# First layer's scaled rows in two fp32r parts instead of three bf16, its input loaded first, the big weights split later, three scalings in eleven on GpSimd

**Profile.** One profiled execution on the slowest core, in us unless ns is written; L12 is line 12 of the kernel. 1 busy time (PEld: TensorE's weight loads), 2 busy tenths in 40 slices (PEclk: granted clock), 3 DMA queues, 4 the chain that ended last, 5 costly groups with the idle time before them and its releaser, 6 DMA issues. The chain is left out here.

```text
span 1264.3 us, 16912 instructions
## 1 busy us (share of the span) xinstructions
PE 1095.0 (87%) x5161; PEld 795.6 (63%) x5178; DVE 819.4 (65%) x1825; ACT 630.7 (50%) x1196; POOL 244.0 (19%) x661
## 2 busy tenths in 40 slices
PE   4561799999999999999999965589999996789898
PEld 3450456666666666666666643367777774578886
DVE  7999346677666776666776666563333353789983
ACT  1444345665566665566655643223343442346574
POOL 1345001110111110111100100130000013565741
PEclk9555799999999999999999996799999998789998
DMA  3223311111111111111111010200000000102222
GB/s 148 69 81 112 114 54 54 46 43 43 57 43 43 43 47 52 52 43 48 44 43 57 1 42 1 87 1 1 1 1 3 1 1 24 47 20 66 60 69 59
DMA packets 56549, 57.38 MB, mean 45 GB/s; under 512 B 14118, under 2 KB 48530, under 8 KB 55954
## 3 DMA queue, kind: packets, MB, share of 16 engines
q1 hardware_dynamic: 55634, 56.18, 14.7%
q10 hardware_dynamic: 832, 0.20, 0.1%
HBM read 36.23 MB, written 11.53 MB: 38 GB/s over the span
## 5 line engine op out<-in xcount | busy, mean ns | idle before, releaser
L805 PE MATMUL bank<-A,wc 128*128 128x512 f32 x1536 | 432.0, 430 | 0.0
L805 PEld LDWEIGHTS bank<-A,wc 128*128 128x128 f32 x1536 | 295.1, 192 | 63.9 <-ACT sq L488 11.7
L648 DVE SCALAR_TENSOR_TENSOR A<-bank,A 128x512 fp32r<-128x512 f32 x256 | 171.7, 682 | 145.7 <-ACT A L475 145.2
L475 ACT ACTIVATE A<-bank 128x512 fp32r<-128x512 f32 x256 | 149.7, 598 | 129.7 <-PE bank L789 126.8
L1183 PE MATMUL bank<-Z,W 128*128 128x512 f32 x768 | 183.4, 395 | 9.1 <-DVE Z L1146 5.8
L1183 PEld LDWEIGHTS bank<-Z,W 128*128 128x128 f32 x768 | 146.0, 191 | 42.6 <-DVE Z L1146 6.5
L1109 ACT ACTIVATE Z<-bank,cols 128x512 f32<-128x512 f32 x128 | 88.1, 690 | 156.3 <-PE bank L1183 155.9
L827 PE MATMUL bank<-A,wc 128*128 128x512 f32 x576 | 161.7, 432 | 2.9 <-DVE A L679 2.9
L486 ACT ACTIVATE Y<-bank,bc 128x512 f32<-128x512 f32 x112 | 76.8, 686 | 126.5 <-PE bank L805 88.4
L789 PE MATMUL bank<-R,W 108*128 108x512 bf16 x256 | 100.7, 396 | 41.6 <-DMA R<-scratch 32.5
L827 PEld LDWEIGHTS bank<-A,wc 128*128 128x128 f32 x576 | 111.7, 196 | 26.6 <-DVE A L679 5.5
(11 more groups left out here) (151 smaller groups left out, 1411.7 us busy)
## 6 DMA issues: line engine op xcount, KB each, us to landing
R<-scratch SPq DMA_DIRECT2D x192, 144.0 KB
scratch<-S SPq DMA_DIRECT2D x44, 192.0 KB, 2.1
GW<-wx SPq DMA_DIRECT2D x64, 129.0 KB, 2.2
xs<-in_xpad SPq DMA_DIRECT2D x1, 2562.5 KB, 11.6
wx<-in_wr SPq DMA_DIRECT2D x1, 2064.0 KB
out<-O SPq DMA_DIRECT2D x16, 128.0 KB, 2.0
wraw<-in_wconv SPq DMA_DIRECT2D x1, 1024.0 KB, 5.4
R<-in_mlp SPq DMA_DIRECT2D x1, 1024.0 KB, 5.2
```

The lines of the kernel that those rows point to most:

```text
L475: nc.scalar.activation(A0[:, slot, 0, r, 1:T1 + 1], P0[r % 2][:, :], ACT.Relu).then_inc(h0_high, 1)
L648: nc.vector.scalar_tensor_tensor(A0[:, slot, 1, r, 1:T1 + 1], P0[r % 2][:, :], 0.0, A0[:, slot, 0, r, 1:T1 + 1].bitcast(F32), ALU.max, ALU ...
L805: mm = nc.tensor.matmul(CONV[s % 2][:, :], wc[:, w, tap, :], A0[:, s % 2, x, r, o:o + T1], start=(n == 0), stop=(n == 23))
```

**Old kernel.**

| what | us |
|---|---|
| time, median of 3 runs | 1267.99 |
| the profiled execution: its time, its span | 1266.06, 1264.3 |
| TensorE busy in the span | 1095.0 (87%) |
| VectorE, ScalarE, GpSimd busy | 819.4, 630.7, 244.0 |
| splitting of the big weights on VectorE (lines 564 to 569), start and end | 7.19 to 15.58 |
| last subtraction of the scaling on GpSimd (line 392), end | 126.92 |
| issue of the first read of the scratch rows | 129.12 |

**Task.**

```python
def _cnorm(x, g, b):
    m = jnp.mean(x, axis=1, keepdims=True)
    v = jnp.var(x, axis=1, keepdims=True, ddof=1)
    return (x - m) * jax.lax.rsqrt(v + EPS) * g[None, :, None] + b[None, :, None]

h = jax.nn.relu(_cnorm(_conv(x, conv0_w, conv0_b, 5, 3), n0_w, n0_b))   # 10 taps, 1 -> 128 channels, stride 5
h = jax.nn.relu(_cnorm(_conv(h, conv1_w, conv1_b, 4, 2), n1_w, n1_b))   # 8 taps, 128 -> 128
h = jax.nn.relu(_cnorm(_conv(h, conv2_w, conv2_b, 2, 1), n2_w, n2_b))   # 4 taps
h = jax.nn.relu(_cnorm(_conv(h, conv3_w, conv3_b, 2, 1), n3_w, n3_b))   # 4 taps
...                                   # MLP, pooling, norm 4, attention, experts
```

**Modification.**

- The scaled product is kept in two parts of fp32r (4 bytes each): ScalarE writes the rounded part, GpSimd subtracts it from the product. `rest` and `middle` are gone.
- Of the eleven scalings of a chunk, those of taps 2, 5 and 8 are done by GpSimd, two taps ahead of its own subtraction.
- The first layer contracts 35 rows instead of 108: eleven rounded rows, eleven remainders, the eleven rounded ones again (for the weights' remainder), and two rows of ones for the bias of the norm, set once in SBUF.
- The scratch rows are read by two DMAs a clip, issued by GpSimd into two slots, instead of three DMAs issued by SyncE into four slots.
- TensorE turns the samples from where they were loaded; GpSimd's copies to a staging tile are gone, and the loops over pairs are written out.
- The samples are loaded ahead of the big weights, and the split of the big weights stands behind the statistics on VectorE.

```diff
+POOL_TAPS = (2, 5, 8)
 ...
-            S = sb("S", [P, SR, 3, CH], BF16, st)
+            S = sb("S", [P, SR, 2, CH], F32R, st)
 ...
-        scratch = nc.dram_tensor("scratch", (ROWS, B * T0), BF16, kind="Internal").ap()
+        scratch = nc.dram_tensor("scratch", (2 * NTAP, B * T0), F32, kind="Internal").ap()
 ...
         def _(sp):
-            sp.dma_start(wraw[:, :, :], a["wconv"]).then_inc(w_in, 16)
+            sp.dma_start(c0[:, :], a["c0"]).then_inc(c0_in, 16)
 ...
+            sp.dma_start(wraw[:, :, :], a["wconv"]).then_inc(w_in, 16)
 ...
         def _(pool):
-            def stage(i):
-                for d in range(2):
-                    waits_behind(pool, x_in, 16, (turned, i * 2 + (d - 1)))
-                    nc.gpsimd.tensor_copy(xst[:, d, 0:W + 5], xs[:, bass.ds(i * (2 * W) + d * W, W + 5)]).then_inc(staged, 1)
             def low(c, k):
                 m = c * NTAP + k
-                pool.wait_ge(mid_ready, m + 1)
-                nc.gpsimd.tensor_tensor(S[:, m % SR, 2, :], rt[:, m % 2, :], S[:, m % SR, 1, :], ALU.subtract)\
-                    .then_inc(low_ready, 1)
+                if k + 2 in POOL_TAPS:
+                    pool.wait_ge(rstd_ready, c + 1)
+                    until(pool, low_ready, m)
+                    o = ps[:, (m + 2) % 3, :].rearrange("p (r q) -> p r q", r=4)
+                    rq = rstd0[:, c * CH:(c + 1) * CH].rearrange("p (q r) -> p r q", r=4)
+                    nc.gpsimd.tensor_tensor(o, phases(c, k + 2), rq, ALU.mult).then_inc(pool_scaled, 1)
+                pool.wait_ge(high_ready, m + 1)
+                nc.gpsimd.tensor_tensor(S[:, m % SR, 1, :], ps[:, m % 3, :], S[:, m % SR, 0, :].bitcast(F32),
+                                        ALU.subtract).then_inc(low_ready, 1)
 ...
+            def load(clip):
+                slot = clip % RSLOTS
+                if clip >= RSLOTS:
+                    pool.wait_ge(conv0_done, 4 * (clip - RSLOTS) + 4)
+                src = scratch[:, clip * T0:(clip + 1) * T0]
+                pool.dma_start(R[0:2 * NTAP, slot, :], src).then_inc(r_in[slot], 16)
+                pool.dma_start(R[2 * NTAP:TAPROWS, slot, :], src[0:NTAP, :]).then_inc(r_in[slot], 16)
 ...
             def borders0(clip, slot):
+                if clip + RSLOTS < B:
+                    load(clip + RSLOTS)
 ...
         def _(act):
-                act.wait_ge(rest_ready, m + 1)
-                nc.scalar.activation(S[:, m % SR, 1, :], rt[:, m % 2, :], ACT.Copy).then_inc(mid_ready, 1)
 ...
-            def rest(c, k):
-                m = c * NTAP + k
-                if k + 1 < NTAP:
-                    scale(m + 1)
-                dve.wait_ge(high_ready, m + 1)
-                if m >= 2:
-                    dve.wait_ge(low_ready, m - 1)
-                nc.vector.tensor_tensor(rt[:, m % 2, :], ps[:, m % 3, :], S[:, m % SR, 0, :], ALU.subtract)\
-                    .then_inc(rest_ready, 1)
-            statistics(dve, quadratic, inverse, rest)
+            def next_scale(c, k):
+                if k + 1 < NTAP and k + 1 not in POOL_TAPS:
+                    scale(c * NTAP + k + 1)
+            statistics(dve, quadratic, inverse, next_scale)
+            dve.wait_ge(w_in, 16)
+            ...                        # the five operations that split the big weights, moved here
 ...
-                nc.tensor.matmul(P0[r % 2][:, :], W0[:, :], R[0:K0ROWS, slot, :]...
+                nc.tensor.matmul(P0[r % 2][:, :], W0[:, :], R[0:RROWS, slot, :]...
```

More of the change, by code:

```diff
@@ L28 @@
 K0ROWS = 3 * ROWS
+TAPROWS = 3 * NTAP
+RROWS = TAPROWS + 2
+RSLOTS = 2
+ONEROWS = 32
 BLK = 16
@@ L120, in statistics @@
 def statistics(eng, pair, begin, tap, ahead=0):
-    pair(0)
-    with eng.Fori(1, PAIRS + ahead) as i:
+    for i in range(PAIRS + ahead):
         pair(i)
@@ L141, in statistics, with taps_before @@
             tap(c, k)
+POOL_TAPS = (2, 5, 8)
+def taps_before(m, on_pool):
+    return sum((i % NTAP in POOL_TAPS) == on_pool for i in range(m))
 def has(g, what):
@@ L161, in audio_kernel @@
         ident = ctx.enter_context(nc.sbuf_tensor("ident", [P, P], F32))
[L162 to L168, removed]
         wm_ready = ctx.enter_context(nc.semaphore("wm_ready"))
         halves = [Half(nc, ctx, i) for i in range(2)]
-        shared = (LG, b3, iota, csT, WM, wm_ready, halves)
         bank = [ctx.enter_context(nc.psum_tensor(f"bank{i}", [P, 512], F32)) for i in range(8)]
@@ L176, in audio_kernel @@
             weights = [kept.enter_context(nc.sbuf_tensor(*x)) for x in
-                       (("R", [P, 4, T0], BF16), ("W1", [P, 2, DM], F32R))]
+                       (("W1", [P, 2, DM], F32R), ("raw", [P, (KC + 1) * DM], F32))]
             convolutions(nc, a, ctx, bank, F, cols, ident, weights)
+            LG = kept.enter_context(nc.sbuf_tensor("LG", [B, KC, T3], F32))
+            b3 = kept.enter_context(nc.sbuf_tensor("b3", [B, 1], F32))
+            iota = kept.enter_context(nc.sbuf_tensor("iota", [P, D + 1], F32))
+            csT = kept.enter_context(nc.sbuf_tensor("csT", [P, B, 2], F32))
+            WM = kept.enter_context(nc.sbuf_tensor("WM", [P, SLOTS, GS, D], F32))
+            shared = (LG, b3, iota, csT, WM, wm_ready, halves)
             tail = TailWeights(nc, ctx, kept)
@@ L206, in convolutions @@
 def convolutions(nc, a, outer, bank, F, cols, ident, mlp_weights):
-    R, W1 = mlp_weights
-    raw1, raw2 = raw_weights(R)
+    W1, raw = mlp_weights
+    raw1, raw2 = raw_weights(raw)
     with ExitStack() as ctx:
@@ L219, in convolutions @@
         wc = sb("wc", [P, 2, 16, P], F32R, convs)
-        W0 = sb("W0", [K0ROWS, P], BF16, convs)
+        W0 = sb("W0", [RROWS, P], F32R, convs)
+        R = sb("R", [P, RSLOTS, T0], F32R, convs)
         selV = sb("selV", [P, 2, VROWS], F32, convs)
@@ L234, in convolutions @@
             xs = sb("xs", [P, XW], F32, st)
-            xst = sb("xst", [P, 2, STEP_T * STR0 + 5], F32, st)
             XT0 = sb("XT0", [ONES + 32, 2, SBLK * P], F32, st)
@@ L246, in convolutions @@
             ps = sb("ps", [P, 3, CH], F32, st)
-            rt = sb("rt", [P, 2, CH], F32, st)
-            S = sb("S", [P, SR, 3, CH], BF16, st)
-            ones_bf = sb("ones_bf", [P, HALF], BF16, st)
+            S = sb("S", [P, SR, 2, CH], F32R, st)
             wraw = sb("wraw", [P, 16, P], F32, st)
             wmean = sb("wmean", [P, 16], F32, st)
[L252 to L256, removed]
+            w0 = sb("w0", [RROWS, 2, P], F32, st)
+            w0k = sb("w0k", [RROWS, 4], F32, st)
+            w0m = sb("w0m", [RROWS, 2], F32, st)
+            w0t = sb("w0t", [RROWS, 2, P], F32, st)
+            w0p = sb("w0p", [RROWS, P], F32R, st)
+            part0 = sb("part0", [RROWS, 3], F32, st)
             rows_of = sb("rows_of", [P, NTILE], F32, st)
@@ L281, in convolutions @@
         tg_in = sem("tg_in")
-        staged = sem("staged")
         turned = sem("turned")
@@ L291, in convolutions @@
         scaled = sem("scaled")
+        pool_scaled = sem("pool_scaled")
         high_ready = sem("high_ready")
-        rest_ready = sem("rest_ready")
-        mid_ready = sem("mid_ready")
         low_ready = sem("low_ready")
@@ L300, in convolutions @@
         psetup = sem("psetup")
-        r_in = [sem(f"r_in{i}") for i in range(4)]
+        r_in = [sem(f"r_in{i}") for i in range(RSLOTS)]
         conv0_done = sem("conv0_done")
@@ L343, in _ @@
             sp.dma_start(TG[BW:BW + 1, :, :], bias_row).then_inc(tg_in, 16)
-            sp.wait_ge(ones_set, 2)
-            for i in range(3 * NTAP, ROWS):
-                sp.dma_start(scratch[i, :].rearrange("(p t) -> p t", p=P), ones_bf[:, :]).then_inc(ones_out, 16)
+            sp.dma_start(wraw[:, :, :], a["wconv"]).then_inc(w_in, 16)
             for m in range(CHUNKS * NTAP):
@@ L351, in _ @@
                 sp.wait_ge(low_ready, m + 1)
[L352 to L370, removed]
+                dst = scratch[k:2 * NTAP:NTAP, :].rearrange("i (p c t) -> c p i t", p=P, c=CHUNKS)[c]
+                sp.dma_start(dst, S[:, m % SR, :, :].bitcast(F32)).then_inc(rows_out[m % SR], 16)
             sp.wait_ge(conv0_done, B * 4)
@@ L377, in _ @@
         def _(pool):
-            pool.wait_ge(x_in, 16)
-            W = STEP_T * STR0
-            def stage(i):
-                for d in range(2):
-                    waits_behind(pool, x_in, 16, (turned, i * 2 + (d - 1)))
-                    nc.gpsimd.tensor_copy(xst[:, d, 0:W + 5], xs[:, bass.ds(i * (2 * W) + d * W, W + 5)]).then_inc(staged, 1)
+            nc.gpsimd.memset(R[ONEROWS:RROWS, :, :].bitcast(F32), 1.0).then_inc(ones_out, 1)
+            pool.wait_ge(ones_out, 1)
             def low(c, k):
                 m = c * NTAP + k
-                pool.wait_ge(mid_ready, m + 1)
-                nc.gpsimd.tensor_tensor(S[:, m % SR, 2, :], rt[:, m % 2, :], S[:, m % SR, 1, :], ALU.subtract)\
-                    .then_inc(low_ready, 1)
-            statistics(pool, stage, lambda c: None, low, 2)
+                if k + 2 in POOL_TAPS:
```

(86 more changed lines are left out.)

**After the run.** Run time went up by 6.0%.

The changed kernel took 1344.09 us (median of 4 runs, 1337.88 to 1353.78) against 1267.95 us before: 1.0599 times as long, 95% interval 1.0515 to 1.0682. Slower by some 76 us, where 26 us of gain was forecast.

The account below looks back on a forecast made before the run. VectorE was to set the pace before the convolutions and TensorE to bind the convolutions, at unchanged cost. Terms: 1268 - 18 - 3 - 4.5 = 1242.5, say 1242 us, range 1230 to 1255.

Parts of the forecast that it names:

- The front: Stretch before the convolutions fill TensorE, paced by VectorE: savings of 18 us in chunks, 3 in the fourth, 4.5 at start.
- the step that said a first-layer matmul keeps its 512 columns and should cost the same: In the convolutions, bound by TensorE: a first-layer matmul keeps its 512 columns, so no change in its cost.
- The named danger: Convolutions: GpSimd's late loads with two slots stop TensorE some 0.5 us on each of 62 clips, near 1274 us; slower 0.05.
- Chunk period: Time between chunk starts before the convolutions: from 24.5 to 18.5 us, with VectorE relieved, so 3 x 6 = 18 us saved.
- Fourth chunk: Last chunk, up to the first layer's first matmul, no statistics beside it: GpSimd's 11.6 us replace VectorE's, 3 us less.
- Start: Kernel start: without the big weights' split in front, statistics begin near 18 us, VectorE's first product having come at 22.50; 4.5 saved.
- The split that moved: End of the front: the moved 8.3 us run beside the last store and the first read, and should cost nothing.

**Why the prediction was wrong.**

The front was forecast well, and the kernel still lost 76 us (1344.09 against 1267.95), because of the step that said a first-layer matmul keeps its 512 columns and should cost the same. It kept its columns, and its row count fell from 108 to 35. Between neighbours that contract 128 rows, a first-layer matmul then cost 0.39 us more: one of them with five neighbours took 1.78 us instead of 1.39. There are 256, and from the first to the last of them the kernel took 692.1 us instead of 594.4.

- **Main cause: the row count.** With the contraction padded to 128 rows by zero weights, and everything else as changed, the kernel took 1244.79 us, 99 us less, and from the first to the last first-layer matmul 600.4 us: 92 of the 98 us went with the row count. With 64 rows it took 1333.91 us, with 65 rows 1250.99. In the kernel before, cutting the rows from 108 to 36 and nothing else cost 64 us.
- **It is a price of the change across a border of 64 rows.** First-layer matmuls of 65, 108 and 128 rows did not pay it. With the 35-row matmuls in adjacent pairs, a pair that stayed together paid 0.39 us once: 3.17 us for two and ten, where twelve at 0.232 us are 2.78. At each change the trace shows the next weight load starting late, 0.35 us of idle time ahead of the 35-row load and 0.24 us ahead of the one that follows; with 128 rows the one that follows starts together with the first-layer matmul. The Trainium skill, page "TensorEngine Tiling (Array Packing)", says in its section "Key Properties" that changing the tiling mode drains TensorE, so that it has to run empty first, and in its section "Available Configurations" names modes of 64 and of 32 rows beside the full 128. The trace agrees with a border between 64 and 65 rows and with a drain; that the array changes its mode in a plain matmul of few rows is inferred from this border, since no row of the trace names the mode.
- **fp32r was not the cause, and added to it.** At 128 rows one fp32r first-layer matmul and its five neighbours took 1.40 us, where bf16 had taken 1.39. But where nothing overlaps, its weight load is exposed, 0.18 us against 0.09, and bf16 with 36 rows paid 0.29 us a matmul instead of 0.39.
- **The clock had a share, behind the row count.** In the first 63 us from the first first-layer matmul the granted clock, which has the levels 1.2 and 2.4 GHz, averaged 0.75, where the kernel before had 0.90 over its first 46 us; with 128 rows and nothing else altered it was 0.85 over 46 us. That is an estimated 11 us more of full-speed time lost than before with 35 rows, and 2 us more with 128. Behind that the clock was 1.00, the level of 2.4 GHz, in all three.
- **The named danger did not come.** Late loads from two slots, issued by GpSimd, were to be the strongest way to a slower kernel. TensorE waited for a scratch read only before the first clip (27.6 us, once), and with 128 rows and all scalings on VectorE the kernel took 1242.13 us with GpSimd's issue and 1242.78 with SyncE's.
- **Chunk period: right.** 18.5 us forecast, 17.9 measured, 24.5 before; 19.9 us gained over three periods where 18 were forecast. The reason given was only half right, and the number in part luck: the removed remainder is what helps. With VectorE doing all eleven scalings the period was 17.9 us too. A scaling on GpSimd took 1,306 ns where the subtraction's 826 had been put in, and beside it VectorE's own scalings took 922 ns against 759 with none on GpSimd.
- **Fourth chunk: mis-sized.** From its start to the first matmul 3 us were to be gained; it was 1.2 (24.1 us after 25.3). GpSimd's three scalings hold it up: without them in this chunk it took 22.2 us against 23.9.
- **Start: right.** Statistics began at 17.8 us where 18 had been said; with the split put back in front, at 21.9. The split that moved ran beside the last store and the first read and ended at 106.45 us, 0.4 us before the first matmul. That it costs nothing held within 0.6 us: with 128 rows, the first matmul came 89.0 us behind the first product, and 88.4 with the split put back in front. GpSimd's issue of the second read took 1.24 us beside the split and 0.53 without it.

The front as a whole gained 26.8 us where 25.5 were forecast, closer than its terms are, since the chunks' surplus covers what the fourth one lacks. Had the row count been left above 64, the forecast of 1242 us, range 1230 to 1255, would have stood: with the contraction padded, the kernel took 1244.79 us, or 1242.13 us with all scalings left on VectorE.

Of the 98 us, 6 do not come from the row count: from first to last the padded first layer takes 600.4 us and not 594.4. Some 3 of them arise in the first 50 us, where the clock was lower (0.85 against 0.90, an estimated 2 us); with the reads issued by SyncE and all scalings on VectorE, at a clock of 0.89, most of these were missing and the stretch took 598.1 us. The other 3 or so are spread evenly over the stretch, some 13 ns a first-layer matmul by the starts in the traces, with either engine's issue and with 65 rows too. What makes them stays open.

**What to carry to other kernels.**

Before shrinking the contraction of a matmul that is interleaved with others, look at the rows of its neighbours: here dropping from 108 to 35 rows lost the overlap twice per matmul, and padding with zero weights to 128 rows got 99 us back, for one more fill of SBUF each on GpSimd and VectorE at the start. Here a count of columns priced the matmul only where its neighbours had the same kind of row count; read the period from one such matmul to the next, in the timeline, and not the duration of its row. And work handed to an engine that stands idle is free only if it is as quick there and keeps out of the way: three scalings on GpSimd gained nothing and cost the last chunk 1.7 us.

**What the runs showed of the hardware that was not expected.**

- The border is sharp: 64 contracted rows, 690.4 us from the first to the last first-layer matmul; 65 rows, 600.7 us.
- The price of a change, there and back, with 512 columns at a granted clock of 1.00: 0.39 us with an fp32r weight load of 0.18 us in between, 0.29 us with a bf16 load of 0.09 us. Idle gaps ahead of the two loads are 0.35 to 0.36 and 0.23 to 0.24 us in both.
- A scaling of 128x256 elements with strided reads took GpSimd 1,306 ns on average; VectorE's mean for the same was 778 ns before the change, 759 with GpSimd only subtracting in the changed kernel, and 922 with three taps in eleven scaled on GpSimd. The Trainium skill, page "SBUF — State Buffer", section "SBUF: two separate sides", says that GpSimd and a VectorE operation with two inputs in SBUF lock each other out of a port that they share. The lengthened durations agree; the lock itself no row shows.
